# Slots of all passes as one sequence, the low part ahead of the routing, and TensorE's attention stage behind the outputs

**Profile.** The page is one execution under the profiler, slowest core; times in us unless marked ns, Lnnn a source line. Parts: engine busy times, 40 slices in busy tenths (PEclk is TensorE's granted clock), DMA queues, the critical chain, the costliest instruction groups (busy, mean ns, idle before and its releaser), DMA issues.

```text
span 1033.8 us, 19790 instructions
## 1 busy us (share of the span) xinstructions
PE 838.6 (81%) x6311; PEld 767.5 (74%) x6311; DVE 667.8 (65%) x2678; ACT 437.4 (42%) x1086; POOL 433.6 (42%) x464
## 2 busy tenths in 40 slices
PE   4999998978858997698987998698876999698910
PEld 2858997877758997598876888588866888687900
DVE  6837988867763566577776777578774776544322
ACT  3415444324214544435543544445642545463500
POOL 4100110430510166372756646365654727573055
PEclk9999998989888998888998998799997899999965
DMA  9994001101124253362543554425634643467222
GB/s 270 414 382 118 21 22 42 67 16 42 72 92 151 79 154 97 98 189 60 160 127 93 159 160 127 128 85 162 206 113 114 185 133 100 148 177 238 73 59 74
DMA packets 117688, 134.55 MB, mean 130 GB/s; under 512 B 14560, under 2 KB 89424, under 8 KB 117584
## 3 DMA queue, kind: packets, MB, share of 16 engines
q1 hardware_dynamic: 104056, 107.01, 32.7%
q0 software_dynamic: 12288, 25.19, 8.0%
q10 hardware_dynamic: 1240, 1.08, 0.4%
HBM read 136.49 MB, written 58.74 MB: 189 GB/s over the span
## 4 chain that ended last, share of the span: by engine, by line
PE 62%; DVE 17%; issue 7%; DMA 6%; ACT 3%; POOL 3%; SPq 2%; DVEq 0%; POOLq 0%; ACTq 0%
PE bank L1739 18%; PE bank L1614 8%; PE bank L1724 6%; PE bank L1726 5%; PE bank L1725 5%; PE bank L1705 2%; DMA xs<-xs_d 2%; PE bank L1603 2%; PE bank L1604 2%; PE bank L1793 2%; PE bank L1605 2%; ACT hid L628 2%; DMA w<-ys_d,idx 2%; DVE rem L938 2%; POOL xs_d L794 2%
## 5 line engine op out<-in xcount | busy, mean ns | idle before, releaser
L628 ACT ACTIVATE hid<-bank,wb 128x256 f32<-128x256 f32 x456 | 180.1, 472 | 268.2 <-PE bank L1726 268.0
L786 POOL DMA_INDIRECT w<-ys_d,idx x192 | 184.4, 960 | 157.5 <-DMA ys_d<-ysb 101.8
L1739 PE MATMUL bank<-wb,hid 128*128 128x128 f32 x1824 | 239.1, 287 | 7.2 <-issue 7.2
L1739 PEld LDWEIGHTS bank<-wb,hid 128*128 128x128 f32 x1824 | 223.6, 200 | 19.4 <-issue 19.4
L794 POOL DMA_INDIRECT xs_d<-xh,idx x192 | 188.5, 982 | 103.7 <-issue 52.0
L1724 PE MATMUL bank<-xT_hi,wb 128*128 128x256 f32 x456 | 146.2, 321 | 40.3 <-issue 38.8
L1726 PE MATMUL bank<-xT_lo,wb 128*128 128x256 f32 x456 | 136.7, 300 | 0.0
L1725 PE MATMUL bank<-xT_hi,wb 128*128 128x256 f32 x456 | 136.3, 299 | 0.0
L610 ACT ACTIVATE hid<-bank,bias 128x512 f32<-128x512 f32 x128 | 85.5, 687 | 119.4 <-PE bank L1605 118.8
L1239 DVE TENSOR_TENSOR xT_lo<-bank,xT_hi 128x256 fp32r<-128x256 f32 x114 | 47.4, 420 | 136.6 <-ACT xT_hi L635 120.1
L1724 PEld LDWEIGHTS bank<-xT_hi,wb 128*128 128x128 f32 x456 | 95.0, 208 | 46.8 <-issue 44.9
(11 more groups left out here) (274 smaller groups left out, 1367.1 us busy)
## 6 DMA issues: line engine op xcount, KB each, us to landing
wb<-pk_d SPq DMA_DIRECT2D x114, 514.0 KB
wb<-pk_d SPq DMA_DIRECT2D x114, 320.0 KB
xs<-xs_d SPq DMA_DIRECT2D x114, 128.0 KB
ys_d<-ysb SPq DMA_DIRECT2D x114, 128.0 KB, 1.9
xs_d<-xs SPq DMA_DIRECT2D x2, 4608.0 KB, 27.2
ys_d<-xs SPq DMA_DIRECT2D x2, 4608.0 KB, 34.5
pk_d<-wb SPq DMA_DIRECT2D x12, 512.0 KB, 3.2
raw<-in_L_ffn_w SPq DMA_DIRECT2D x4, 1024.0 KB, 8.7
```

The lines of the kernel that those rows point to most:

```text
L628: ins = A.activation(hid[s % 2][:, f, 0:W], bank[(2 * s + i) % NH_PS][:, (f % 2) * W:(f % 2 + 1) * W], ACT.Gelu, bias=wb1[s % 2][:, 2 * F ...
L786: G.indirect_dma_start(out=gy[:, t % RING, k], out_offset=None, in_=ys_d[r % 2][:, :], in_offset=bass.IndirectOffsetOnAxis(ap=idx[r % 2][: ...
L1739: ins = T.matmul(ys_ps[:, t * D:(t + 1) * D], hid[s % 2][:, f, t * P:(t + 1) * P], wb2[s % 2][:, f * D:(f + 1) * D], start=(f == 0), stop= ...
```

**Starting point.**

- median of 3 runs: 1037.24 us (1036.26 to 1038.2)
- profiled execution: 1035.56 us, span 1033.8 us
- PE (TensorE matmul) busy: 838.6 us, 81%
- PEld (weight load) busy: 767.5 us, 74%
- DVE (VectorE) busy: 667.8 us, 65%
- ACT (ScalarE) busy: 437.4 us, 42%
- POOL (GpSimd) busy: 433.6 us, 42%
- mean granted TensorE clock: 0.905 of full speed

**Computes.**

```python
def moe_layer(x, rw, rb, g, b, w1, b1, w2, b2):          # four layers, E = 4, F = 512
    logits = einsum('bsh,he->bse', x, rw) + rb
    vals, idx = top_k(softmax(logits), 2)
    vals = vals / vals.sum(-1, keepdims=True)
    xhat = layernorm(x)
    xe = xhat[None] * g + b                              # per expert
    h = gelu(einsum('ebsh,ehf->ebsf', xe, w1) + b1)
    y = einsum('ebsf,efh->ebsh', h, w2) + b2
    comb = einsum('bsk,bske->bse', vals, one_hot(idx, E))
    return einsum('bse,ebsh->bsh', comb, x[None] + y)

xn = layernorm(x)
out = x + attention(xn) + moe_layer_3(moe_layer_2(moe_layer_1(moe_layer_0(xn))))
```

**Change tried.** The six passes become one sequence of 114 slots on each engine. Rows and weights of a pass's first slots are loaded in the last two slots of the pass before (rows of slots 0 and 1 at slot 17, of slot 2 at slot 18); TensorE transposes slots 0 and 1 there, and computes the hidden layer of slot 0 at the end of slot 18. ScalarE takes the high part ahead of the gelu of the slot before it, and VectorE the low part ahead of the early part of the routing. TensorE takes attention's stage behind the outputs. For all but the first half, routing goes in four groups of four tiles, so normalised rows and indices are made for four tiles at a time, GpSimd's root for three of the groups lies among the gathers, and the last rows are normalised at slot 13 (before: 14).

```diff
-    GROUPS = ((0, 4), (4, 8))
-    NQ = len(GROUPS)
+    PAIRS0 = ((0, 4), (4, 8))
+    PAIRS = ((0, 2), (2, 4), (4, 6), (6, 8))
...
+        def groups(r):
+            return PAIRS if r else PAIRS0
+
         def group_of(pair_end):
-            for q, (a, z) in enumerate(GROUPS):
+            for q, (a, z) in enumerate(PAIRS):
                 if z == pair_end:
                     return q
             return None
...
+        def beside(s):
+
+            p, k = divmod(s - 2, NS)
+            return p + 1 < NP and 0 <= k - 2 < NPAIR
...
-            for p in range(NP):
-                g0 = p * NS
-                load_xs(g0)
-                load_xs(g0 + 1)
-                load_wb2(g0 + 1)
-                load_xs(g0 + 2)
-                load_wb1(g0 + 2)
-                for k in range(NS):
-                    g = g0 + k
-                    if g + 3 < NP * NS:
-                        fetch(g + 3)
-                    if k > 0:
-                        store_y(g - 1)
-                        if g + 1 < NP * NS:
-                            load_wb2(g + 1)
-                    if k + 3 < NS:
+            load_xs(0)
+            load_xs(1)
+            load_wb2(1)
+            load_xs(2)
+            load_wb1(2)
+            for g in range(LAST + 1):
+                p, k = divmod(g, NS)
+                if g + 3 <= LAST:
+                    fetch(g + 3)
+                if g > 0:
+                    store_y(g - 1)
+                    if g + 1 <= LAST:
+                        load_wb2(g + 1)
+                if g + 3 <= LAST:
+                    if k < NS - 3 or k == NS - 1:
                         load_xs(g + 3)
-                    if k + 1 < NS and g + 3 < NP * NS:
-                        load_wb1(g + 3)
-                    if p == NP - 1 and k in (3, 5, 7, 9):
-                        store_out(NP, k - 3)
-                store_y(g0 + NS - 1)
+                    load_wb1(g + 3)
+                    if k == NS - 2:
+
+                        load_xs(g + 2)
+                        load_xs(g + 3)
+                if p == NP - 1 and k in (3, 5, 7, 9):
+                    store_out(NP, k - 3)
+            store_y(LAST)
...
-            for p in range(NP):
-                g0 = p * NS
-                act.wait_ge(pe_tx, g0 + 2)
-                keep_hi(g0, 0).then_inc(act_tx, 1)
-                keep_hi(g0 + 1, 1).then_inc(act_tx, 1)
-                gelu(g0)
-                for k in range(NS):
-                    g = g0 + k
-                    if p + 1 < NP:
-                        for q, (a, z) in enumerate(GROUPS):
-                            if k == z - 1 + 6:
-                                r_weigh(p + 1, q)
-                    if k + 1 < NS:
-                        gelu(g + 1)
-                    if k + 2 < NS:
-                        act.wait_ge(pe_tx, g + 3)
-                        ins = keep_hi(g + 2, 0)
-                        if p + 1 < NP and 0 <= k - 2 < NPAIR:
-                            if k >= 4:
-                                act.wait_ge(pe_ys, g)
-                            ins = keep_rows(k - 2)
-                        ins.then_inc(act_tx, 1)
-                    attend(g)
+            def keep_tx(s):
+
+                p, k = divmod(s - 2, NS)
+                act.wait_ge(pe_tx, s + 1)
+                ins = keep_hi(s, 0)
+                if beside(s):
+                    if k >= 4:
+                        act.wait_ge(pe_ys, s - 2)
+                    ins = keep_rows(k - 2)
+                ins.then_inc(act_tx, 1)
+
+            act.wait_ge(pe_tx, 2)
+            keep_hi(0, 0).then_inc(act_tx, 1)
+            keep_hi(1, 1).then_inc(act_tx, 1)
+            gelu(0)
+            for g in range(LAST + 1):
+                p, k = divmod(g, NS)
+                if p + 1 < NP:
+                    for q, (a, z) in enumerate(PAIRS):
+                        if k == z + 5:
+                            r_weigh(p + 1, q)
+                if g + 2 <= LAST and k != NS - 2:
+                    keep_tx(g + 2)
+                if g < LAST:
+                    gelu(g + 1)
+                attend(g)
+                if g + 2 <= LAST and k == NS - 2:
+                    keep_tx(g + 2)
...
-                    if r < NP and t == HT - 4:
-                        r_deviation(r, 0)
+                    for q in range(len(PAIRS)):
+                        if r < NP and t == min(tiles(r, q).stop, HT - 4) + 3 and q + 1 < len(PAIRS):
+                            r_deviation(r, q)
...
-                else:
-                    r_deviation(r, 0)
                 if r < NP:
-                    r_deviation(r, 1)
-                    scatter_group(r, 0)
-                    pool.wait_ge(dve_idx, ranked(r, 1))
-                    for t in range(2 * GROUPS[1][0], HT):
-                        scatter(r, t)
-                        if t == HT - 4 and p + EXD < NG:
-                            exact_root(var, 2 * (p + EXD) + 1)
+                    if r == 1:
+                        r_deviation(r, 0)
+                    for q in range(len(PAIRS)):
+                        if r == 1 and q + 1 < len(PAIRS):
+                            r_deviation(r, q + 1)
+                        scatter_group(r, q)
+                        if r > 1 and q == 0:
+                            r_deviation(r, len(PAIRS) - 1)
...
-                for q in range(NQ):
-                    z, ts = GROUPS[q][1], tiles(q)
+                for q, (a, z) in enumerate(PAIRS):
                     if early:
                         if k == z + 3:
                             r_choose(r, q)
...
                             r_index(r, q)
                     else:
                         if k == z + 4:
-                            r_normalise(r, ts.start, 2)
+                            r_normalise(r, 2 * a, 2)
                         if k == z + 5:
                             r_weights(r, q)
-                            r_normalise(r, ts.start + 2, 3)
-                        if k == z + 6:
-                            r_normalise(r, ts.start + 5, 3)
-                            if q == NQ - 1:
+                            r_normalise(r, 2 * a + 2, 2)
+                            if z == NPAIR:
                                 r_table(r)
...
-            for p in range(NP):
-                g0 = p * NS
-                keep_lo(g0, 0)
-                keep_lo(g0 + 1, 1)
-                for k in range(NS):
-                    g = g0 + k
-                    if k > 0:
-                        keep_y(g - 1)
-                    attend(g)
-                    routing(p, k, True)
-                    if k + 2 < NS:
-                        keep_lo(g + 2, 0)
-                    routing(p, k, False)
-                    exact(p, k)
-                    if p == NP - 2 and 15 <= k < 19:
-                        add_x((k - 15) * GT, GT)
-                    if p == NP - 1 and 10 <= k < 14:
-                        if k == 10:
-                            dve.wait_ge(dve_out, B)
-                        add_x(HT + (k - 10) * GT, GT)
-                keep_y(g0 + NS - 1)
+            keep_lo(0, 0)
+            keep_lo(1, 1)
+            for g in range(LAST + 1):
+                p, k = divmod(g, NS)
+                if g > 0:
+                    keep_y(g - 1)
+                if g < LAST and k == NS - 1:
+                    keep_lo(g + 1, 0)
+                attend(g)
+                if g + 2 <= LAST and k != NS - 2:
+                    keep_lo(g + 2, 0)
+                routing(p, k, True)
+                routing(p, k, False)
+                exact(p, k)
+                if p == NP - 2 and 15 <= k < 19:
+                    add_x((k - 15) * GT, GT)
+                if p == NP - 1 and 10 <= k < 14:
+                    if k == 10:
+                        dve.wait_ge(dve_out, B)
+                    add_x(HT + (k - 10) * GT, GT)
+            keep_y(LAST)
...
-            for p in range(NP):
-                g0 = p * NS
-                if p > 0:
-                    pe.wait_ge(dve_lo, g0)
-                to_tx(g0, 0)
-                to_tx(g0 + 1, 1).then_inc(pe_tx, 2)
-                slot_hidden(g0)
-                for k in range(NS):
-                    g = g0 + k
-                    b = batch_at(g, 0, 2)
-                    if b is not None:
-                        spread_results(b)
-                    if k + 1 < NS:
-                        slot_hidden(g + 1)
-                    if k + 2 < NS:
-                        pe.wait_ge(dve_lo, g + 2)
-                        ins = to_tx(g + 2, 0)
-                        if p + 1 < NP and 0 <= k - 2 < NPAIR:
-                            ins = rows_to_tx(p + 1, k - 2)
-                        ins.then_inc(pe_tx, 1)
+            def transposes(s):
+                pe.wait_ge(dve_lo, s)
+                ins = to_tx(s, 0)
+                if beside(s):
+                    ins = rows_to_tx((s - 2) // NS + 1, (s - 2) % NS - 2)
+                ins.then_inc(pe_tx, 1)
+
```

(86 more changed lines are left out.)

**Predicted.** Slots were taken as set by TensorE-VectorE waits, with a drain between passes. 29.5 + 16 + 8 - 20 = 33.5 us, plus a few for the clock, some 41 us: 996 us, range 974 to 1015.

**Effect.** Faster: a run takes 0.88% less time than it did.

The changed kernel took 1030.31 us (median of 13 runs, 1020.46 to 1035.68), the kernel before 1036.47 us (median of 13 runs, 1033.59 to 1040.81). The ratio is 0.9912, with a 95% interval from 0.9891 to 0.9934: by the ratio some 9 us faster, and 34 us above the forecast of 996 us. The profiled execution of the changed kernel took 1020.93 us, one of its shorter ones. A run more than 1.5% longer than the shortest of its kernel is left out of every ratio.

A forecast was written before the change was run, and what follows sets the result against it.

The forecast's parts named there:

- the drain between passes: At the five pass boundaries TensorE waits 5.9 us each for rows and low part; nearly all of 29.5 us goes.
- The low part ahead of the routing: Within a pass, VectorE's earlier low part saves half of TensorE's 32.6 us left ahead of the first hidden matmul: 16 us.
- Outputs ahead of attention's stage: Within a slot, VectorE gets some 2 us more; 8 of 10.6 us of waits for transposed probabilities go.
- The gathers, 20 us back: After each boundary VectorE arrives some 4 us before the first gathered pair can; 20 us lost over five boundaries.
- The clock: TensorE's clock must recover after each boundary's drain; without the drain, a few microseconds gained beyond the 33.5 us sum.
- Four routing groups, "off the path": Splitting routing into four groups starts scatters earlier, off the path here; no gain was counted.
- The strongest way to the other side: GpSimd becomes the path through gathers, roots and scatters; two to three microseconds more a pass, 1045 us; slower 0.05.

**Why the prediction was wrong.**

**The main cause.** The change was forecast to take away the drain between passes: TensorE's wait for the next pass's rows and the wait for their low part, 29.5 us over five boundaries. In the profiled executions these two waits were 26.7 us before and 24.5 us after; the rows' own share was 20.5 us before and 21.6 us after. The rows were asked for earlier in the program, but not earlier than TensorE came to want them. Two things held them. First, they can be loaded only when the pass's last scatter has landed, and GpSimd's list has a root for the exact variance among the last scatters. In the kernel before it waited 0.4 to 3.0 us for VectorE; in the changed kernel, which starts the scatters earlier with its four routing groups, it waited 8.2 to 9.9 us in the first four passes, and the scatters still ended in slot 17. Second, SyncE issues the rows in slot 17 behind a load of the next weights, and that load waits for the gelu of slot 18. With the root put behind the scatters alone the kernel took 1020.13 us, and the waits for rows stayed at 20.5 us; with the rows issued ahead of the weight load alone it took 1018.04 us, with 14.1 us of these waits left; with both it took 1003.56 us, with 1.0 us left. By the ratios to the kernel before, both together are worth about 28 us, where the gain fell 32 us short (41 us forecast, 9 us measured); 18 us of the 28 are seen in the stretches at the boundaries. The step that failed was to take a load as done in time because its place in the list had moved, without reading what stands ahead of it in its own queue and what its semaphore waits for.

**Where such a wait is served.** The Trainium skill, "DMA: Bandwidth & Descriptors", section "Anatomy of one DMA — SWDGE (gpsimd) path", states that DMA engines do not wait on semaphores and that such a wait happens on the issuing sequencer, before dispatch. That section is on GpSimd's path; on SyncE's queue the trace of the changed kernel shows the same: SyncE itself stood for 188.2 us in 85 waits for a gelu, and the row loads behind those weight loads came after.

```profile
SPq L506 <- ACT hid L644: 188.2, 85, 8.9
```

**The low part ahead of the routing, 16 us.** The second step that failed. TensorE's wait ahead of the hidden layer (38.8 us in the kernel before) was counted at half, as if VectorE's routing would fit elsewhere. It fell to 8.6 us, and the wait ahead of the outputs rose from 7.2 to 44.3 us. With the low part put back behind the routing in the changed kernel, the two were 45.9 and 12.8 us, and the time did not rise: 1025.94 us, 0.9885 of the kernel before where the changed kernel has 0.9912, with overlapping intervals. The term is worth nothing that these runs can measure. That VectorE's work per slot is the same, so that TensorE meets it at one place or the other, is the likely reason; what the wait ahead of the outputs is for the profile does not say.

**Outputs ahead of attention's stage, 8 us.** Right: with attention's stage put back ahead of the outputs the kernel took 1038.53 us, 9 to 10 us more than the changed kernel by the ratios and as much as the kernel before.

**The gathers, 20 us back.** The wait came as forecast: without part of the drain, VectorE waits in slots 1 to 8 for gathers that start only when the last results are stored, 29.8 us over the passes where it waited for none before. Its 34.0 us of before, which the prediction took as waits inside the passes, lie behind the last slot. What the new waits cost in time was not measured by itself, and 20 us do not show: with routing in two groups again they were 32.2 us, and slots 0 to 13 took 424.0 us, 2.4 us more than in the kernel before.

**The clock.** The forecast added "a few microseconds" to a sum of 33.5 us and came to 41, so it counted 7.5 us for the clock, from no row. In the profiled executions the mean granted clock of the passes rose from 0.92 to 0.96, and TensorE's busy time there fell by 10.5 us with more matmuls, while its idle time fell by only 5.0 us. So two thirds of what the profiles show as gained is shorter busy time of TensorE, and goes with the clock; what raised the clock was not tested, and a run of median length has a lower one than the profiled run (0.908 against 0.926).

**Four routing groups, "off the path".** Right in sum only. With two groups put back the time was the same within the intervals (1025.67 us; 0.9884 of the kernel before against 0.9912), but slots 0 to 13 took 23.7 us less, and slots 13 to 17 and the boundaries 26.4 us more. Four groups start the scatters earlier at the price of slower routing slots, and as long as the rows are not loaded earlier for it, that buys nothing. Whether two groups would still be level with root and rows both moved was not tried.

**The strongest way to the other side.** For a slower kernel (1045 us, at 5%) the forecast named three root operations among GpSimd's gathers and GpSimd's last scatter ahead of the early row loads. The late last scatter is part of what happened, but the root that held it was another, the one among the scatters, and together with the weight load it took the gain away and not more: the kernel became 0.9% faster and not slower. Reading GpSimd's list for what that root waits for would have put it into the sum.

**What to carry to other kernels.**

When a transfer is moved to an earlier place in a list, its gain is read from three things and not from the place: what its semaphore waits for and when that ends, what stands ahead of it in the issuing engine's own queue, and whether some small operation on the producer's list waits for another engine. When the idle time survives a change, look for two holders: here the wait for rows at the boundaries went from 21.6 to 20.5 us with one repair, to 14.1 us with the other and to 1.0 us with both. And a wait that vanishes in front of one instruction is a gain only if it has not appeared in front of the next on the same engine.

**What the runs showed of the hardware.**

A row load's time differed with what had been issued just ahead of it. In the changed kernel's chain one took 2.05 us from issue to landing (414.91 us), where the last weight load had gone out 3.9 us earlier, and one of the same size 3.53 us (766.65 us), where the weight load L506 of 514 KB had gone out 0.59 us earlier. Runs of the changed kernel spread over 1.5% (1020.46 to 1035.68 us), those of the kernel before over 0.7%. The spread goes with the clock: the seven runs of 1030 us and more have a mean granted clock of 0.908 to 0.918, the six shorter ones 0.922 to 0.930. Why the clock differs from run to run was not found.
